# Values copied on VectorE and spread by SBUF-to-SBUF transfers, with unused TensorE products ahead of the first scores

## The chip, the cores and the metric

One NeuronCore of a Trainium2 chip. The metric is device time in microseconds of one execution of the whole program; the median of three runs is taken.

## The reference

```python
x = x + einsum('bct,bcd->bdt', x, weights[conditions])       # layer 0, x: (128, 32, 256) f32
# layer 1: attention over a paged cache, H=8 heads of q, G=4 of k and v, HD=32, blocks of 16 keys
q, k, v = x @ Wq.T, x @ Wk.T, x @ Wv.T                        # q, k: rms norm, then rotary by pos
pos = kv_lens[:, None] + arange(32)
blk = block_tables[b, pos // 16]; off = pos % 16
k_blocks = k_blocks.at[blk, :, off, :].set(k)                 # new rows go into the cache first,
v_blocks = v_blocks.at[blk, :, off, :].set(v)                 # for all 128 sequences
k_all, v_all = k_blocks[block_tables], v_blocks[block_tables]
allowed = (kpos <= pos) & (kpos > pos - 128)                  # window of 128 keys
p = softmax(where(allowed, q @ k_all.T * SCALE, -inf))
x = x + (p @ v_all) @ Wo.T
```

Two sequences may name the same cache block, so every sequence's new keys and values must be in place before any sequence's blocks are read.

## The kernel before

The 128 sequences of 32 rows are 32 tiles of 128 rows (4 sequences each). A first part works tile by tile through layer 0, the projection to K and V and then to Q; GpSimd scatters the new rows into `new_rows`, they are read back, merged by VectorE into copies of the written blocks (`lay_back`), and stored as `updated_k` and `updated_v`. The attention then takes two tiles (a group of 8 sequences, 128 cache blocks of 8 KB for K and as many for V) at a time: GpSimd gathers the blocks from the cache, then those that were updated over them. VectorE turns K and V blocks in 32x32 squares; TensorE turns V once more (`turn_v`) and ScalarE copies that out of PSUM (`keep_v`), so that keys lie on the partitions. Each tile is two stages `j`; on TensorE a stage is `attend(j-4)`, `score(j)`, `turn_v(j-1)`, `turn_p(j-2)` and, every second one, the output projection. All engines run in program order with semaphores, and the attention cannot begin until the first updated blocks have been stored and gathered.

Of the kernel before, what the change touches and what calls it, by code (L numbers as in the profile page):

```python
# [27 lines left out]
ALU = mybir.AluOpType  # L28
ACT = mybir.ActivationFunctionType
AX = mybir.AxisListType  # L30
# [25 lines left out]
CH = KEYS // 2  # L56
NW = WR * B
# [10 lines left out]
def constants():  # L68

    p = np.arange(P)  # L70
    key_slot, key_off = np.arange(KEYS) // BLOCK, np.arange(KEYS) % BLOCK
# [31 lines left out]
def build(nc, at, x, cond, table, kv_lens, l0_w, wq, wk, wv, wo, q_scale, k_scale, k_blocks, v_blocks, consts, out):  # L103
    with ExitStack() as ctx:
# [76 lines left out]
        DIAG = SQ[:, 0:512]  # L181
        TABS = [region(27648 + 1024 * i, NT * HD).rearrange("p (j d) -> p j d", d=HD) for i in range(4)]
# [3 lines left out]
        def spare(at_, n):  # L186
# [19 lines left out]
        VT = [region(14336, BW), region(6144, BW)]  # L206
# [3 lines left out]
        VR = [region(25088 + 1024 * i, 1024) for i in range(2)]  # L210
        ON = [region(27136 + D * i, D) for i in range(2)]
        AT = [region(27648 + D * i, D) for i in range(2)]
        Y = [region(28160 + D * i, D) for i in range(2)]
# [13 lines left out]
        P_PS, V_PS, Y_PS = PS[4:6], PS[6], PS[7][:, 0:D]  # L227
# [31 lines left out]
        kt_set, vt_set, q_scaled, qt_set, lower_set, mask_set, repeat_set = (sem(n) for n in (  # L259
            "kt_set", "vt_set", "q_scaled", "qt_set", "lower_set", "mask_set", "repeat_set"))  # L260
        scored, lowest, probs, p_turned, p_kept, v_turned, v_kept = (sem(n) for n in (
            "scored", "lowest", "probs", "p_turned", "p_kept", "v_turned", "v_kept"))
# [7 lines left out]
        KEY_STEPS = ((9, 18), (19, 25), (26, 30), (31, None))  # L270

        QC, QN = 8, NT // 8
        Q_FIRST = 5
# [34 lines left out]
        def _(sp):  # L308
# [35 lines left out]
            with sp.Fori(0, NG) as g:  # L344
                for b2 in range(2):
                    sp.wait_ge(y_set, 2 * g + b2 + 1)
                    sp.dma_start(out_tiles[bass.ds(2 * g + b2, 1)].rearrange("o p t -> p (o t)"),
                                 Y[b2]).then_inc(y_sent[b2], 16)
# [5 lines left out]
        def _(pool):  # L354
# [33 lines left out]
            def put_rows(n):  # L388

                pool.wait_ge(k_scaled, n + 1)  # L390
                for j in range(*KEY_CHUNKS[n]):
                    pool.indirect_dma_start(new_rows, bass.IndirectOffsetOnAxis(row_idx[:, j:j + 1], 0), ROW[:, j, :], None,  # L392
                                            bounds_check=NW * BLOCK - 1, oob_is_err=False).then_inc(rows_out, 16)

            for q in range(8):
                if q % 2 == 0:
                    add_eye(q // 2)
                w_diag(q)
                if q == 5:
# [4 lines left out]
                    pool.wait_ge(lhs_tok_set, 1)  # L404
# [4 lines left out]
            pool.wait_ge(row_set, 1)  # L409
            pool.wait_ge(rows_filled, 16)  # L410
            for n in range(KC):
                put_rows(n)
# [56 lines left out]
            def asked(n):  # L469
                return n // 2 + 2, (keys, values)[n % 2]  # L470

            for n in range(NT - 2):
                if n >= 2:
                    g, (buf, got, cache, new) = asked(n - 2)
                    if g < NG:
                        gather_new(g, buf, got, new)
                g, (buf, got, cache, new) = asked(n)
                if g < NG:
                    if n % 2 == 0:
                        pool.wait_ge(kt_set, n + 2)  # L480
                    else:
                        pool.wait_ge(vt_set, n + 1)
                    gather_cache(g, buf, got, cache)

                pool.wait_ge(qt_set, n + 1)
                pool.wait_ge(q_rstd, (n + 2) // QN + 1)
                scale_q(n + 2)
                mask(n + 2)


        @block.vector
        def _(dve):
# [98 lines left out]
            for s in range(BACK):  # L591
                same = SAME[s % 2]
                link(dve.tensor_scalar(same, ROWS, blk[:, s:s + 1], None, ALU.is_equal))  # L593
                dve.tensor_tensor_reduce(out=SAME_W[s % 2], in0=same, in1=c("writer"), scale=1.0, scalar=0.0,  # L594
                                         op0=ALU.mult, op1=ALU.max, accum_out=match[:, s:s + 1]).then_inc(dve_step, 1)
                steps[0] += 1
            dve.wait_ge(dve_step, steps[0])


            link(dve.tensor_scalar(miss, match, 0.0, SKIP, ALU.is_gt, ALU.mult))  # L600
            link(dve.tensor_tensor(blk[:, 0:SLOTS], blk[:, 0:SLOTS], miss, ALU.add))
            lhs = [a.rearrange("p (s k) -> p s k", k=PADDED) for a in LHS]
            place = c("seq_of_slot").unsqueeze(2).to_broadcast([P, 8, PADDED])
            link(dve.tensor_tensor(lhs[0], blk.unsqueeze(1).to_broadcast([P, 8, PADDED]), place, ALU.mult))
            link(dve.tensor_scalar(miss, match, 0.0, SKIP, ALU.is_equal, ALU.mult))
            link(dve.scalar_tensor_tensor(blk[:, 0:SLOTS], match, -1.0, miss, ALU.add, ALU.add))
            dve.tensor_tensor(lhs[1], blk.unsqueeze(1).to_broadcast([P, 8, PADDED]), place, ALU.mult).then_inc(lhs_set, 1)

            per_off = [P, WR, BLOCK]
            dve.wait_ge(over_ps, 1)  # L610
            dve.tensor_tensor(row_of.rearrange("p (j o) -> p j o", o=BLOCK), c("off").unsqueeze(1).to_broadcast(per_off),
                              rep_row.unsqueeze(2).to_broadcast(per_off), ALU.add).then_inc(dve_step, 1)
            steps[0] += 1
            link(dve.tensor_scalar(lost, PS[6][:, 64:64 + WR * BLOCK], 0.0, SKIP, ALU.is_gt, ALU.mult))
            link(dve.tensor_tensor(row_of, row_of, lost, ALU.add))

            for by, wide, bit, at_, to in ((8, 39, 3, row_of, row_shifted), (4, 35, 2, row_shifted, row_of),
                                           (2, 33, 1, row_of, row_shifted), (1, T, 0, row_shifted, row_of)):
                link(dve.tensor_tensor(lost[:, 0:wide], at_[:, by:by + wide], at_[:, 0:wide], ALU.subtract))
                link(dve.scalar_tensor_tensor(to[:, 0:wide], lost[:, 0:wide], bits[:, bit:bit + 1], at_[:, 0:wide],  # L620
                                              ALU.mult, ALU.add))
            dve.tensor_tensor(LHS_TOK.rearrange("p (s t) -> p s t", t=T), row_of[:, 0:T].unsqueeze(1).to_broadcast([P, TPS, T]),
                              c("seq_in_tile").unsqueeze(2).to_broadcast([P, TPS, T]), ALU.mult).then_inc(lhs_tok_set, 1)

# [28 lines left out]

            rope_keys(0)
            dve.wait_ge(row_ps, 1)
            dve.tensor_copy(row_idx, PS[6][:, 128:128 + NT]).then_inc(row_set, 1)

# [13 lines left out]
            def rotate_q(n):  # L671
                tiles = slice(QN * n, QN * (n + 1))
                qt = q3[:, tiles, :].rearrange("p j (h d) -> p j h d", d=HD)
                ta, tb = (a.rearrange("p (j h d) -> p j h d", j=QN, h=H) for a in (TA, TB))
                wide = [P, QN, H, HD]
                dve.wait_ge(q_squared, n + 1)
                dve.tensor_reduce(ss, SQ.rearrange("p (h d) -> p h d", d=HD), AX.X, ALU.add).then_inc(q_summed, 1)
                dve.tensor_tensor(ta, qt, COS_Q[:, tiles, :].unsqueeze(2).to_broadcast(wide), ALU.mult).then_inc(dve_step, 1)
                for half in range(2):
                    dve.tensor_tensor(tb[:, :, :, HALF * half:HALF * (half + 1)],  # L680
                                      qt[:, :, :, HALF * (1 - half):HALF * (2 - half)],
                                      SIN_Q[:, tiles, HALF * half:HALF * (half + 1)].unsqueeze(2).to_broadcast([P, QN, H, HALF]),
# [5 lines left out]
                dve.reciprocal(RSTD_Q[:, QN * H * n:QN * H * (n + 1)], sd).then_inc(q_rstd, 1)  # L688
# [19 lines left out]
            for n in range(Q_FIRST + 1, QC):  # L708
                rotate_q(n)
# [5 lines left out]
            def turn(buf, turned, got, done, g, p, half):  # L715
# [3 lines left out]
                dve.transpose(turned[p][:, cols].rearrange("p (g k o) -> p g o k", g=G // 2, o=BLOCK),  # L719
                              buf[p][:, cols].rearrange("p (g o d) -> p g o d", g=G // 2, d=HD)).then_inc(done, 1)  # L720
# [35 lines left out]
            def stage(n, m, i):  # L756

                b2, p, loop = m % 2, m // 2 % 2, not isinstance(n, int)
                new, more = loop or n < NT, loop or (n < NT and (m % 2 == 0 or n + 1 < NT))
                g = 2 * i + p  # L760
                turn_args = ((VG, VT, v_in, vt_set, g, p), (KG, KT, k_in, kt_set, g + 1, 1 - p))[b2]
                for c_ in range(2):
                    j, m8 = 2 * n + c_, (2 * m + c_) % 8
                    if more:
                        turn(*turn_args, c_)
# [10 lines left out]
                    if c_ == 1 and (loop or 3 <= n):  # L776
                        sent = 16 * (g - 2 if b2 == 0 else g - 1)
                        add_res(n - 3, 1 - b2, sent if loop or n >= 5 else None)

            for half in range(2):  # L780
# [11 lines left out]
        def _(act):  # L792
# [37 lines left out]
            for j in range(NT):  # L830
# [8 lines left out]
                if j == 8:  # L839
# [17 lines left out]
            def root_q(n):  # L857

                act.wait_ge(q_summed, n + 1)
# [293 lines left out]
```

## Time and profile before

| | |
|---|---|
| median of 3 runs | 434.88 us (434.51 to 442.21) |
| the profiled execution's own time | 434.47 us |
| its span in the profile | 432.6 us |
| busy: TensorE / VectorE / ScalarE / GpSimd | 342.9 / 345.5 / 270.9 / 222.6 us |
| TensorE's granted clock, mean of the span | 0.898 |

Times of rows are microseconds from the span's start. The busy time of an engine is a sum over stages with different limits, so it is read by stretches: the first part up to about 108 us, the turn-over of the new rows from there to about 174 us, and the attention after it. An idle engine that is not the last to be waited for costs nothing. A busy TensorE is not one at its peak: a matmul takes longer at a lower granted clock.

### The profile page before, as it was taken

To read this page: it belongs to the slowest core of one execution; us is meant where nothing else is said; L and a number is where in the kernel's file an instruction comes from. 1 tells how busy PE (TensorE), PEld (TensorE's weight loads), DVE (VectorE), ACT (ScalarE), POOL (GpSimd) and SP (SyncE) were. 2 spreads that over 40 slices of the span, in tenths; PEclk is the share of its full clock that TensorE was granted. 3 is DMA by queue.
4 is the path that set the end of the run, shared out by engine and by line. 5 is a ranking of instruction groups with operands and counts; after the bars stand their busy time and mean duration, and the time that the engine had idled before them with its cause. 6 is when DMAs were issued, how large, how long until landed. Compare 5 with 4: busy or idle time off the path is not lost.

```text
span 432.6 us, 13047 instructions
## 1 busy us (share of the span) xinstructions
PE 342.9 (79%) x5032; PEld 261.8 (61%) x5032; DVE 345.5 (80%) x637; ACT 270.9 (63%) x869; POOL 222.6 (51%) x247
## 2 busy tenths in 40 slices
PE   0399989996041003599999999999999999999996
PEld 0177878875030001377777777777777777777774
DVE  3999976899225992866798999989898998989842
ACT  1357677645010120575788888888888887888882
POOL 1323388777800104544575767667575766756200
PEclk9999999999758555555999999999999999999998
DMA  5999396122599546322234342333334343342101
GB/s 172 270 428 323 114 379 240 50 78 78 156 290 354 185 175 230 124 72 70 78 105 141 101 133 85 114 126 118 118 89 132 100 128 99 104 143 68 48 25 38
DMA packets 39894, 63.61 MB, mean 147 GB/s; under 512 B 12827, under 2 KB 34235, under 8 KB 35424
## 3 DMA queue, kind: packets, MB, share of 16 engines
q0 software_dynamic: 11760, 33.16, 23.7%
q1 hardware_dynamic: 21376, 17.59, 13.0%
q10 hardware_dynamic: 6736, 12.58, 8.9%
q8 instruction: 12, 0.20, 0.2%
q14 instruction: 10, 0.08, 0.1%
HBM read 93.08 MB, written 21.50 MB: 265 GB/s over the span
## 4 chain that ended last, share of the span: by engine, by line
PE 56%; DVE 16%; DMA 10%; POOL 9%; issue 7%; SPq 1%; ACT 1%; POOLq 0%; DVEq 0%
PE bank L1080 16%; PE bank L1046 12%; PE bank L1058 8%; PE bank L1067 8%; PE bank L1090 8%; POOL new_rows L392 7%; DMA arena<-new_rows 5%; PE bank L1038 4%; DVE arena L697 2%; DMA arena<-in_v_blocks,ints 2%; POOL arena L384 1%; DMA arena<-updated_v,ints 1%; DMA consts<-in_consts 1%; DVE arena L594 1%; DVE arena L593 1%
## 5 line engine op out<-in xcount | busy, mean ns | idle before, releaser
L719 DVE STREAM_TRANSPOSE arena<-arena 128x1024 f32<-128x1024 f32 x64 | 120.8, 1890 | 9.5 <-DMA arena<-updated_v,ints 9.5
L896 ACT ACTIVATE arena<-bank,arena 128x176 f32<-128x176 f32 x256 | 99.7, 405 | 17.6 <-DVE arena L727 17.6
L727 DVE TENSOR_REDUCE arena<-bank 128x2 f32<-128x352 f32 x128 | 59.9, 507 | 29.6 <-PE bank L1046 29.6
L1080 PEld LDWEIGHTS bank<-arena 88*64 88x64 f32 x2048 | 67.2, 142 | 14.3 <-issue 10.8
L1080 PE MATMUL bank<-arena 88*64 88x32 f32 x2048 | 74.4, 227 | 0.8 <-DVE arena L742 0.2
L903 ACT ACTIVATE arena<-bank 88x512 f32<-88x512 f32 x128 | 69.0, 589 | 3.1 <-PE bank L1058 3.1
L440 POOL TENSOR_SCALAR arena<-consts,small 128x176 f32<-128x176 f32 x32 | 28.2, 881 | 67.9 <-PE bank L1046 67.8
L909 ACT ACTIVATE arena<-bank 88x512 f32<-88x512 f32 x64 | 38.0, 594 | 39.6 <-PE bank L1067 39.3
L1046 PE MATMUL bank<-arena 32*64 32x176 f32 x1024 | 57.2, 341 | 0.0
L896 ACT ACTIVATION_READ_ACCUMULATOR arena<-bank,arena 128x1 f32 x256 | 52.9, 207 | 0.0
L1067 PE MATMUL bank<-consts,arena 128*88 128x128 f32 x256 | 43.5, 296 | 7.8 <-DVE arena L719 7.7
L1038 PE MATMUL bank<-arena 32*128 32x352 bf16 x128 | 21.7, 334 | 35.1 <-DVE arena L719 33.7
L1024 PE MATMUL bank<-wq_t,q_rows 128*128 128x256 f32 x128 | 31.0, 403 | 21.5 <-ACT q_rows L855 21.4
L1058 PE MATMUL bank<-consts,arena 64*88 64x64 f32 x1024 | 43.7, 228 | 0.0
L392 POOL DMA_INDIRECT new_rows<-arena,ints x32 | 37.8, 1182 | 9.6 <-issue 9.6
L1024 PEld LDWEIGHTS bank<-wq_t,q_rows 128*128 128x128 f32 x128 | 25.4, 202 | 26.8 <-ACT q_rows L855 23.0
L1058 PEld LDWEIGHTS bank<-consts,arena 64*88 64x88 f32 x1024 | 33.8, 125 | 12.7 <-issue 12.7
L1046 PEld LDWEIGHTS bank<-arena 32*64 32x64 f32 x1024 | 34.3, 140 | 11.9 <-issue 11.2
L1067 PEld LDWEIGHTS bank<-consts,arena 128*88 128x88 f32 x256 | 25.9, 128 | 25.4 <-issue 16.8
L1090 PE MATMUL bank<-wo_t,arena 128*128 128x256 f32 x128 | 36.8, 411 | 1.3 <-DVE arena L754 1.3
L954 PE MATMUL bank<-arena,q_rows 128*128 128x256 f32 x128 | 33.7, 388 | 0.0
L697 DVE COPY_PREDICATED arena<-bank,arena 128x2048 f32<-128x2048 int32 x6 | 14.2, 2409 | 20.3 <-DMA arena<-new_rows 20.3
(137 smaller groups left out, 530.2 us busy)
## 6 DMA issues: line engine op xcount, KB each, us to landing
x_res<-in_x SPq DMA_DIRECT2D x4, 1024.0 KB, 8.5
out<-arena SPq DMA_DIRECT2D x32, 128.0 KB, 1.7
arena<-new_rows SPq DMA_DIRECT2D x3, 1024.0 KB, 15.4
arena<-new_rows ACTq DMA_DIRECT2D x3, 1024.0 KB, 18.2
updated_k<-arena SPq DMA_DIRECT2D x3, 1024.0 KB, 9.8
updated_v<-arena ACTq DMA_DIRECT2D x3, 1024.0 KB, 6.1
consts<-in_consts SPq DMA_DIRECT2D x1, 885.5 KB, 5.0
l_rows<-q_rows SPq DMA_DIRECT2D x1, 512.0 KB, 3.0
```

The lines of the kernel that those rows point to most:

```text
L392: pool.indirect_dma_start(new_rows, bass.IndirectOffsetOnAxis(row_idx[:, j:j + 1], 0), ROW[:, j, :], None, bounds_check=NW * BLOCK - 1, oo ...
L719: dve.transpose(turned[p][:, cols].rearrange("p (g k o) -> p g o k", g=G // 2, o=BLOCK), buf[p][:, cols].rearrange("p (g o d) -> p g o d", ...
L727: ins = dve.tensor_reduce(NMAX[m][:, 2 * r:2 * r + 2], S_PS[2 * c_ + r][:, 0:2 * KEYS].rearrange("p (y k) -> p y k", k=KEYS), AX.X, ALU.min)
L896: ins = act.activation(PR[c_][:, u, :], S_PS[2 * c_ + r][:, KEYS * y:KEYS * (y + 1)], ACT.Exp, bias=NMAX[m][:, u:u + 1], scale=-1.0, accum ...
L903: ins = act.activation(PT[m % 4][0:CH, 512 * x:512 * (x + 1)], P_PS[x][0:CH, :], ACT.Copy)
L1024: ins = pe.matmul(PS[2 + j % 4][:, 0:D], XT[j][:, P * half:P * (half + 1)], WQ_T[:, D * half:D * (half + 1)], start=(half == 0), stop=(hal ...
L1038: pe.matmul(S_PS[2 * c_ + r][:, 0:2 * KEYS].rearrange("p (y k) -> p y k", k=KEYS), REPEAT[rows, :], MASK[n2][rows, :].unsqueeze(1).to_broa ...
L1046: ins = pe.matmul(S_PS[2 * c_ + r][64 * x:64 * (x + 1), KEYS * y:KEYS * (y + 1)], QT[n2][rows, 64 * g:64 * (g + 1)], keys_of(KT[p], g, n2) ...
L1058: ins = pe.transpose(P_PS[x][0:CH, at_:at_ + 64], PR[m % 2][rows, u, CH * ch:CH * (ch + 1)], ident[rows, 64 * x:64 * (x + 1)])
L1067: ins = pe.transpose(V_PS[0:CH, P * (2 * x + ch):P * (2 * x + ch + 1)], keys_of(VT[p], 2 * y + x, n2)[:, CH * ch:CH * (ch + 1)], ident)
L1080: ins = pe.matmul(O_PS[c_][64 * x:64 * (x + 1), 64 * y + HD * r:64 * y + HD * (r + 1)], PT[m % 4][0:CH, at_:at_ + 64], VR[n2][0:CH, from_: ...
L1090: ins = pe.matmul(Y_PS, AT[b2][:, P * y:P * (y + 1)], WO_T[:, D * y:D * (y + 1)], start=(y == 0), stop=(y == 1))
```

## The change

V no longer goes through a VectorE transpose, a TensorE transpose and a ScalarE copy. `lay_v` copies the gathered V block on VectorE with its axes reordered, and the SyncE queue spreads it by eight SBUF-to-SBUF transfers a group into the layout that `attend` reads. The order of the keys inside a group is changed to match (`constants`, `keys_of`). The halves of a K turn are now one a tile in place of two in every second tile. TensorE runs 32 products of 512 columns whose result nobody reads, in four bursts of 8, after Q's projection. In the first part, the scatter of the new rows begins earlier on GpSimd, the search for matching blocks is moved behind the first keys on VectorE, V's read-back waits for two of K's three, and the last 8 of Q's 32 tiles are normed and rotated in parts of two inside the first four tiles of the attention.

```diff
+            def stay_busy(count):
+                for _ in range(count):
+                    pe.matmul(PS[6][:, :], ident, CST[:, 0:512], start=True, stop=True)
+            pe.wait_ge(idx_set, 2)
+            stay_busy(8)
+            pe.wait_ge(rows_back[0][ORDER[0]], 16)
+            stay_busy(8)
+            pe.wait_ge(laid, WR)
+            stay_busy(8)
+            for j in range(WR):
+                pe.wait_ge(upd_k_stored[j], 16)
+            stay_busy(8)
...
-            def turn_v(m):
-                y, n2, p = m % 2, m // 2 % 2, m // 4 % 2
-                for x in range(2):
-                    for ch in range(2):
-                        ins = pe.transpose(V_PS[0:CH, P * (2 * x + ch):P * (2 * x + ch + 1)],
-                                           keys_of(VT[p], 2 * y + x, n2)[:, CH * ch:CH * (ch + 1)], ident)
-                ins.then_inc(v_turned, 1)
...
-            def keep_v(v, m):
-                act.wait_ge(v_turned, v + 1)
-                act.activation(VR[m // 2 % 2][0:CH, 512 * (m % 2):512 * (m % 2 + 1)], V_PS[0:CH, :], ACT.Copy).then_inc(v_kept, 1)
...
+            def lay_v(g, p, half):
+                dve.wait_ge(v_in[p], 16 * (g - p) + 32)
...
+                dve.tensor_copy(V_LAID[p].rearrange("p (o c g d) -> p c o g d", o=OFFS, c=2, d=HD)[:, half, :, :, :],
+                               VG[p].rearrange("p (g o d) -> p o g d", g=G, d=HD)[:, OFFS * half:OFFS * (half + 1), :, :]).then_inc(v_laid, 1)
...
+            def spread(g, p):                                 # SyncE
+                sp.wait_ge(v_laid, 2 * g + 2)
+                if not isinstance(g, int) or g >= 2:
+                    sp.wait_ge(summed_o, 4 * g - 4)
+                for b2 in range(2):
+                    for rg in range(TPS):
+                        first = T * rg + PADDED * b2
+                        to = 1024 * b2 + 2 * P * rg
+                        sp.dma_start(VR[p][0:CH, to:to + 2 * P], V_LAID[p][first:first + SLOTS, :]).then_inc(v_spread[p][b2], 16)
...
             def score(j, m):
...
+                            if g == 3 and r == 1 and (not isinstance(j, int) or j >= 3):
+                                pe.wait_ge(p_kept, j - 2)
...
                     pe.wait_ge(p_kept, j - 3)
-                    pe.wait_ge(v_kept, j - 2 if m % 2 == 0 else j - 3)
+                    if m % 2 == 0:
+                        pe.wait_ge(v_spread[1 - m // 4][m // 2 % 2], 64 * (i + m // 4))
                     attend((m - 4) % 8)
...
             for n in range(4):                                # VectorE
                 stage(n, n, 0)
+                rotate_q(Q_AHEAD + n)
...
                 if q == 5:                                    # GpSimd, between layer 0's weights
-                    pool.wait_ge(lhs_set, 1)
...
+                    pool.wait_ge(row_set, 1)
+                    pool.wait_ge(rows_filled, 16)
+                    put_rows(0, 3)
                 if q == 6:
-                    get_base(ORDER[1])
-                    get_base(ORDER[2])
+                    put_rows(3, 7)
...
-                if n == Q_FIRST:                              # ScalarE
-                    act.wait_ge(rows_out, 16 * NT)
+                if n == Q_FIRST + 1:
+                    act.wait_ge(rows_back[0][ORDER[1]], 16)
                     for j in ORDER:
                         act.dma_start(*read_back(j, 1)).then_inc(rows_back[1][j], 16)
```

## Rows read from the trace of the kernel before

**Rows 1.** Busy time by stretch: PE, PEld, DVE, ACT, POOL, PEclk, DMA, GB/s
```profile
170.00:190.00 20.00, 12.38 (x131) 8.10 (x132) 12.97 (x18) 10.22 (x39) 12.52 (x16) 0.50 0.34 103
210.00:420.00 210.00, 209.20 (x4026) 158.12 (x4018) 189.30 (x362) 178.47 (x614) 128.34 (x154) 1.00 0.34 105
```

**Rows 2.** Groups of instructions by shape, 210 to 420 us
```profile
L719 DVE STREAM_TRANSPOSE arena<-arena 128x1024 f32<-128x1024 f32 x54 | 102.1, 1891 | 0.0
...
L1067 PE MATMUL bank<-consts,arena 128*88 128x128 f32 x224 | 35.7, 282 | 0.0
L909 ACT ACTIVATE arena<-bank 88x512 f32<-88x512 f32 x56 | 33.2, 594 | 31.5 <-PE bank L1067 31.3
```

**Rows 3.** The chain of waits, 110 to 176 us: start, length, what
```profile
116.21 20.01 DMA arena<-new_rows
...
143.77 6.96 DVE arena L697 x3
...
174.29 1.90 DVE arena L719
```

More of the change, by code:

```diff
@@ L56 @@
 CH = KEYS // 2
+OFFS = BLOCK // 2
 NW = WR * B
@@ L209, in build @@
         QT = [region(24576 + D * i, D) for i in range(2)]
-        VR = [region(25088 + 1024 * i, 1024) for i in range(2)]
+        VR = [region(6144, BW), region(25088, BW)]
         ON = [region(27136 + D * i, D) for i in range(2)]
         AT = [region(27648 + D * i, D) for i in range(2)]
-        Y = [region(28160 + D * i, D) for i in range(2)]
+        Y = [region(1408 + D * i, D) for i in range(2)]
         QS = [region(30208 + D * i, D) for i in range(2)]
@@ L258, in build @@
         v_in = [sem(f"v_in{i}") for i in range(2)]
[L259 to L262, printed above, removed]
+        kt_set, v_laid, q_scaled, qt_set, lower_set, mask_set, repeat_set = (sem(n) for n in (
+            "kt_set", "v_laid", "q_scaled", "qt_set", "lower_set", "mask_set", "repeat_set"))
+        scored, lowest, probs, p_turned, p_kept = (sem(n) for n in (
+            "scored", "lowest", "probs", "p_turned", "p_kept"))
+        v_spread = [[sem(f"v_spread{i}{b2}") for b2 in range(2)] for i in range(2)]
         inverted, summed_o, divided, at_set, y_done, y_set = (sem(n) for n in (
@@ L269, in build, with q_part, q_buffers @@
         KC = len(KEY_CHUNKS)
-        KEY_STEPS = ((9, 18), (19, 25), (26, 30), (31, None))
-        QC, QN = 8, NT // 8
-        Q_FIRST = 5
+        KEY_STEPS = ((9, 12), (17, 24), (25, 28), (29, None))
+        Q_PARTS = tuple((j, j + 4) for j in range(0, 24, 4)) + tuple((j, j + 2) for j in range(24, NT, 2))
+        Q_FIRST, Q_AHEAD, QC = 4, 6, len(Q_PARTS)
+        def q_part(j):
+            return next(n for n, (a, b) in enumerate(Q_PARTS) if a <= j < b)
+        def q_buffers(n):
+            a, b = Q_PARTS[n]
+            return [buf[:, 0:D * (b - a)] for buf in ((SQ, TA, TB) if n < Q_AHEAD else (WQ_T, TA_LATE, TB_LATE))]
         def table_parts(cos_tab, sin_tab, g0):
@@ L343, in _, with store @@
             out_tiles = out.rearrange("(j s) c t -> j (s c) t", s=TPS)
-            with sp.Fori(0, NG) as g:
+            def spread(g, p):
+                sp.wait_ge(v_laid, 2 * g + 2)
+                if not isinstance(g, int) or g >= 2:
+                    sp.wait_ge(summed_o, 4 * g - 4)
                 for b2 in range(2):
-                    sp.wait_ge(y_set, 2 * g + b2 + 1)
-                    sp.dma_start(out_tiles[bass.ds(2 * g + b2, 1)].rearrange("o p t -> p (o t)"),
-                                 Y[b2]).then_inc(y_sent[b2], 16)
+                    for rg in range(TPS):
+                        first = T * rg + PADDED * b2
+                        to = 1024 * b2 + 2 * P * rg
+                        sp.dma_start(VR[p][0:CH, to:to + 2 * P], V_LAID[p][first:first + SLOTS, :]).then_inc(v_spread[p][b2], 16)
+            def store(n, b2):
+                sp.wait_ge(y_set, n + 1)
+                sp.dma_start(out_tiles[bass.ds(n, 1)].rearrange("o p t -> p (o t)"), Y[b2]).then_inc(y_sent[b2], 16)
+            spread(0, 0)
+            spread(1, 1)
+            store(0, 0)
+            with sp.Fori(1, NG // 2) as i:
+                for p in range(2):
+                    spread(2 * i + p, p)
+                    store(4 * i + 2 * p - 3, 1)
+                    store(4 * i + 2 * p - 2, 0)
+            for n in range(NT - 3, NT):
+                store(n, n % 2)
             for b2 in range(2):
@@ L386, in get_base, with put_rows @@
                                             bounds_check=CACHE - 1, oob_is_err=False).then_inc(base_in[j], 16)
-            def put_rows(n):
-                pool.wait_ge(k_scaled, n + 1)
-                for j in range(*KEY_CHUNKS[n]):
+            def put_rows(a, b):
+                for j in range(a, b):
+                    for n in range(KC):
+                        if j == KEY_CHUNKS[n][0]:
+                            pool.wait_ge(k_scaled, n + 1)
                     pool.indirect_dma_start(new_rows, bass.IndirectOffsetOnAxis(row_idx[:, j:j + 1], 0), ROW[:, j, :], None,
@@ L403, in _ @@
                     pool.wait_ge(tables_q, 4)
-                    pool.wait_ge(lhs_tok_set, 1)
                     get_base(ORDER[0])
-                if q == 6:
-                    get_base(ORDER[1])
-                    get_base(ORDER[2])
[L409 to L412, printed above, removed]
+                    get_base(1)
+                if q == 5:
+                    pool.wait_ge(row_set, 1)
+                    pool.wait_ge(rows_filled, 16)
+                    put_rows(0, 3)
+                if q == 6:
+                    put_rows(3, 7)
+            pool.wait_ge(lhs_set, 1)
+            get_base(0)
+            put_rows(7, NT)
             def gather_cache(g, buf, got, cache):
@@ L465, in _ @@
             gather_new(1, VG, v_in, upd[1])
-            def asked(n):
-                return n // 2 + 2, (keys, values)[n % 2]
             for n in range(NT - 2):
[L473 to L483, printed above, removed]
+                g = n // 2 + 2
+                if n % 2 == 0 and g < NG:
+                    pool.wait_ge(kt_set, n + 2)
+                    gather_cache(g, *keys[:3])
+                if n % 2 == 1 and g < NG:
+                    gather_new(g, KG, k_in, upd[0])
+                    gather_new(g, VG, v_in, upd[1])
                 pool.wait_ge(qt_set, n + 1)
-                pool.wait_ge(q_rstd, (n + 2) // QN + 1)
+                pool.wait_ge(q_rstd, q_part(n + 2) + 1)
                 scale_q(n + 2)
                 mask(n + 2)
+                if n % 2 == 0 and g < NG:
+                    pool.wait_ge(v_laid, n + 2)
+                    gather_cache(g, *values[:3])
         @block.vector
@@ L588, in _ @@
                 dve.tensor_tensor(*part, ALU.mult).then_inc(tables_q, 1)
[L591 to L597, printed above, removed]
@@ L600, in _ @@
[L600 to L605, printed above, removed]
@@ L606, in _ @@
[L606 to L621, printed above, removed]
@@ L652, in rope_keys @@
                 dve.wait_ge(k_scaled, n + 1)
+            dve.wait_ge(tables_k, 4)
+            dve.wait_ge(tables_q, 4)
             rope_keys(0)
+            per_off = [P, WR, BLOCK]
+            dve.wait_ge(over_ps, 1)
+            dve.tensor_tensor(row_of.rearrange("p (j o) -> p j o", o=BLOCK), c("off").unsqueeze(1).to_broadcast(per_off),
+                              rep_row.unsqueeze(2).to_broadcast(per_off), ALU.add).then_inc(dve_step, 1)
+            steps[0] += 1
+            link(dve.tensor_scalar(lost, PS[6][:, 64:64 + WR * BLOCK], 0.0, SKIP, ALU.is_gt, ALU.mult))
@@ new lines, in _ @@
+            link(dve.tensor_tensor(row_of, row_of, lost, ALU.add))
+            for by, wide, bit, at_, to in ((8, 39, 3, row_of, row_shifted), (4, 35, 2, row_shifted, row_of),
+                                           (2, 33, 1, row_of, row_shifted), (1, T, 0, row_shifted, row_of)):
+                link(dve.tensor_tensor(lost[:, 0:wide], at_[:, by:by + wide], at_[:, 0:wide], ALU.subtract))
+                link(dve.scalar_tensor_tensor(to[:, 0:wide], lost[:, 0:wide], bits[:, bit:bit + 1], at_[:, 0:wide],
+                                              ALU.mult, ALU.add))
@@ L655, in _ @@
+            dve.tensor_tensor(LHS_TOK.rearrange("p (s t) -> p s t", t=T), row_of[:, 0:T].unsqueeze(1).to_broadcast([P, TPS, T]),
+                              c("seq_in_tile").unsqueeze(2).to_broadcast([P, TPS, T]), ALU.mult).then_inc(lhs_tok_set, 1)
             dve.wait_ge(row_ps, 1)
             dve.tensor_copy(row_idx, PS[6][:, 128:128 + NT]).then_inc(row_set, 1)
+            for s in range(BACK):
+                same = SAME[s % 2]
+                link(dve.tensor_scalar(same, ROWS, blk[:, s:s + 1], None, ALU.is_equal))
+                dve.tensor_tensor_reduce(out=SAME_W[s % 2], in0=same, in1=c("writer"), scale=1.0, scalar=0.0,
+                                         op0=ALU.mult, op1=ALU.max, accum_out=match[:, s:s + 1]).then_inc(dve_step, 1)
+                steps[0] += 1
@@ new lines, in _ @@
+            dve.wait_ge(dve_step, steps[0])
+            link(dve.tensor_scalar(miss, match, 0.0, SKIP, ALU.is_gt, ALU.mult))
+            link(dve.tensor_tensor(blk[:, 0:SLOTS], blk[:, 0:SLOTS], miss, ALU.add))
+            lhs = [a.rearrange("p (s k) -> p s k", k=PADDED) for a in LHS]
+            place = c("seq_of_slot").unsqueeze(2).to_broadcast([P, 8, PADDED])
+            link(dve.tensor_tensor(lhs[0], blk.unsqueeze(1).to_broadcast([P, 8, PADDED]), place, ALU.mult))
+            link(dve.tensor_scalar(miss, match, 0.0, SKIP, ALU.is_equal, ALU.mult))
@@ L658, in _ @@
+            link(dve.scalar_tensor_tensor(blk[:, 0:SLOTS], match, -1.0, miss, ALU.add, ALU.add))
+            dve.tensor_tensor(lhs[1], blk.unsqueeze(1).to_broadcast([P, 8, PADDED]), place, ALU.mult).then_inc(lhs_set, 1)
             for n in range(1, KC):
@@ L671, in rotate_q @@
             def rotate_q(n):
-                tiles = slice(QN * n, QN * (n + 1))
+                a, b = Q_PARTS[n]
+                tiles, j = slice(a, b), b - a
+                sq, ta, tb = q_buffers(n)
                 qt = q3[:, tiles, :].rearrange("p j (h d) -> p j h d", d=HD)
-                ta, tb = (a.rearrange("p (j h d) -> p j h d", j=QN, h=H) for a in (TA, TB))
-                wide = [P, QN, H, HD]
+                ta, tb = (buf.rearrange("p (j h d) -> p j h d", j=j, h=H) for buf in (ta, tb))
+                wide = [P, j, H, HD]
                 dve.wait_ge(q_squared, n + 1)
-                dve.tensor_reduce(ss, SQ.rearrange("p (h d) -> p h d", d=HD), AX.X, ALU.add).then_inc(q_summed, 1)
+                dve.tensor_reduce(ss[:, 0:H * j], sq.rearrange("p (h d) -> p h d", d=HD), AX.X, ALU.add).then_inc(q_summed, 1)
                 dve.tensor_tensor(ta, qt, COS_Q[:, tiles, :].unsqueeze(2).to_broadcast(wide), ALU.mult).then_inc(dve_step, 1)
@@ L707, in _ @@
                 lay_back(i)
-            for n in range(Q_FIRST + 1, QC):
-                rotate_q(n)
+            rotate_q(Q_FIRST + 1)
             dve.tensor_copy(REPEAT.rearrange("p (r t) -> p r t", t=T),
@@ L718, in turn @@
                 cols = slice(BW // 2 * half, BW // 2 * (half + 1))
[L719 to L720 removed]
+                dve.transpose(turned[p][:, cols].rearrange("p (g k o) -> p g o k", g=G, o=OFFS),
+                              buf[p][:, cols].rearrange("p (g o d) -> p g o d", g=G, d=HD)).then_inc(done, 1)
+            def lay_v(g, p, half):
+                dve.wait_ge(v_in[p], 16 * (g - p) + 32)
+                if not isinstance(g, int) or g >= 2:
+                    for b2 in range(2):
+                        dve.wait_ge(v_spread[p][b2], 32 * (g - p))
+                dve.tensor_copy(V_LAID[p].rearrange("p (o c g d) -> p c o g d", o=OFFS, c=2, d=HD)[:, half, :, :, :],
+                               VG[p].rearrange("p (g o d) -> p o g d", g=G, d=HD)[:, OFFS * half:OFFS * (half + 1), :, :]).then_inc(v_laid, 1)
             def lowest_of(j, m):
@@ L758, in stage @@
                 b2, p, loop = m % 2, m // 2 % 2, not isinstance(n, int)
-                new, more = loop or n < NT, loop or (n < NT and (m % 2 == 0 or n + 1 < NT))
+                new, more = loop or n < NT, loop or n + 2 < NT
                 g = 2 * i + p
-                turn_args = ((VG, VT, v_in, vt_set, g, p), (KG, KT, k_in, kt_set, g + 1, 1 - p))[b2]
                 for c_ in range(2):
                     j, m8 = 2 * n + c_, (2 * m + c_) % 8
-                    if more:
-                        turn(*turn_args, c_)
+                    if more and c_ == 0:
+                        turn(KG, KT, k_in, kt_set, g + 1, 1 - p, b2)
                     if loop or 2 <= j < NS + 2:
@@ L778, in stage @@
                         add_res(n - 3, 1 - b2, sent if loop or n >= 5 else None)
+                    if not loop and 1 <= n <= 2:
+                        lay_v(n - 1, n - 1, c_)
+                    elif b2 == 1 and (loop or n + 1 < NT):
+                        lay_v(g + 1, 1 - p, c_)
             for half in range(2):
@@ L904, in keep_p, with stage @@
                 ins.then_inc(p_kept, 1)
-            def keep_v(v, m):
-                act.wait_ge(v_turned, v + 1)
-                act.activation(VR[m // 2 % 2][0:CH, 512 * (m % 2):512 * (m % 2 + 1)], V_PS[0:CH, :], ACT.Copy).then_inc(v_kept, 1)
-            def stage(j, m):
+            def stage(j, m, g):
                 loop = not isinstance(j, int)
@@ L914, in stage @@
                     exps(j, m)
-                    keep_v(j, m)
+                if not loop and j % 2 == 1 and j // 2 + Q_AHEAD < QC:
+                    n = j // 2 + Q_AHEAD
+                    root_q(n)
+                    if n + 1 < QC:
+                        square_q(n + 1)
                 if loop or 1 <= j:
@@ L919, in _ @@
             for j in range(8):
-                stage(j, j)
-            with act.Fori(1, NT // 4) as i:
+                stage(j, j, j // 4)
+            with act.Fori(1, NT // 4 - 1) as i:
                 for m in range(8):
-                    stage(8 * i + m, m)
-            stage(NS, 0)
+                    stage(8 * i + m, m, 2 * i + m // 4)
+            for j in range(NS - 8, NS + 1):
+                stage(j, j % 8, j // 4)
         @block.tensor
@@ L1092, in project_o, with stage @@
                 ins.then_inc(y_done, 1)
-            def stage(j, m, n):
+            def stage(j, m, n, i):
                 loop = not isinstance(j, int)
@@ L1125, in _ @@
             for j in range(8):
-                stage(j, j, j // 2)
+                stage(j, j, j // 2, 0)
             with pe.Fori(1, NT // 4) as i:
                 for m in range(8):
-                    stage(8 * i + m, m, 4 * i + m // 2)
+                    stage(8 * i + m, m, 4 * i + m // 2, i)
             for j in range(NS, NS + 6):
-                stage(j, j % 8, j // 2)
+                stage(j, j % 8, j // 2, j // 8)
 def kernel(x, itok_B_1_198, itok_Bx257_0_4111, itok_B_37_3939, L0_cond_weights, L1_cond_Wq, L1_cond_Wk, L1_cond_Wv,
```

78 lines of the change are left out of this document (39 added, 39 removed).

## The prediction

> In the attention TensorE is the limit: it is busy 209.2 of 210 us at full clock [rows 1], and 224 V transposes, four a stage, make that 56 stages of 3.75 us [rows 2]. The change takes the V transposes away, 35.7 us over 56 stages or 0.64 us each, so TensorE alone would need about 3.1 us a stage, 6.2 us a tile. ScalarE loses a 0.59 us copy a stage and stays below that. VectorE is at 189.3 us over 28 tiles, 6.76 us a tile [rows 1]; it swaps a 1.89 us transpose a tile for a copy of as many elements. No row has that copy; I estimate 1.1 us, which leaves 6.0 us a tile. Two engines at nearly the same load, in program order, will not mesh perfectly: I take 3.3 us a stage, 0.45 less, times 60 stages, 27 us.
>
> Ahead of that, the attention starts at 174.3 us, 23.6 us after V was merged at 150.7, and the first K read-back took 20 us, sharing the transfers with V's [rows 3]. An earlier scatter, K read back first and a V store that no longer stands behind Q's last parts should bring the start forward by some 15 us. The start ran at clock 0.50 [rows 1]; warm products give perhaps 8 us there, but Q's last parts, moved into the first four tiles, take about as much on VectorE. Sum: 27 + 15, about 42 us, so 393 us.
>
> Strongest way to the other side: gathered K, now wanted earlier in a tile, and eight more transfers a group on loaded queues arrive late, and every tile waits for them at 8.7 us in place of 7.5, which costs 35 us against 15 won, 455 us.
>
> I predict 393 us, 8 times in 10 between 378 and 412; faster by over 2% 0.92, within 2% 0.05, slower 0.03.

## The result and the profile after

The change made the kernel slower.

| | before | after |
|---|---|---|
| median | 438.54 us (434.51 to 445.63, 4 runs) | 460.98 us (449.64 to 466.59, 4 runs) |
| profiled execution, its span | 434.47, 432.6 us | 449.64, 447.8 us |
| TensorE's granted clock, mean of the span | 0.898 | 0.85 |
| ratio after to before, 95% interval | | 1.038, 1.026 to 1.050 |

The ratio compares only the executions of each kernel that lie near its fastest, so it is smaller than that of the medians.

The page after, with its row of the granted clock in 40 slices of 11.2 us (9 is 90% or more, 5 is half):

```profile
span 447.8 us, 12702 instructions
PE 363.1 (81%) x4840; PEld 269.1 (60%) x4840; DVE 317.6 (71%) x649; ACT 252.8 (56%) x822; POOL 225.6 (50%) x247
PEclk9999999999656999555569979799659699699799
```

The attention begins in slice 16. The clock stays at half in slices 17 to 20 and dips again and again behind slice 23. The same stretches as [rows 1], the last from 230 us, and 210 to 230 us between them; columns PE, PEld, DVE, ACT, POOL (busy us and count), PEclk, DMA share, GB/s:

```profile
170.00:190.00 20.00, 8.76 (x108) 4.70 (x106) 13.56 (x28) 13.84 (x43) 4.87 (x5) 0.68 0.17 35
210.00:230.00 20.00, 20.00 (x250) 14.68 (x249) 15.14 (x33) 12.56 (x41) 10.79 (x12) 0.50 0.54 129
230.00:420.00 190.00, 177.71 (x3284) 133.74 (x3282) 143.63 (x314) 134.35 (x493) 121.29 (x142) 0.86 0.60 152
```

In the loop TensorE is idle for 12.3 of 190 us and the mean clock is 0.86, where [rows 1] had 0.8 of 210 us and 1.00. Ahead of that it is busy without a gap from 210 to 230 us, at a clock of 0.50. The groups that answer to [rows 2], from 230 to 420 us, with two more:

```profile
L754 DVE STREAM_TRANSPOSE arena<-arena 128x1024 f32<-128x1024 f32 x24 | 48.9, 2038 | 9.2 <-DMA arena<-updated_k,ints 9.2
L763 DVE COPY arena<-arena 128x1024 f32<-128x1024 f32 x25 | 17.6, 704 | 0.0
...
L1141 PE MATMUL bank<-arena 88*64 88x32 f32 x1552 | 61.0, 236 | 12.3 <-ACT arena L948 11.3 <-issue 0.7
L948 ACT ACT_TABLE_LOAD x5 | 6.4, 1283 | 0.1
```

1,552 products of the weighted sum, 32 a stage, are 48.5 stages in 190 us: 3.92 us each, where it was 3.75. The copy of V takes 0.70 us where a transpose took 1.89. New are two idle columns, VectorE's for `updated_k` and TensorE's for ScalarE, and five table loads on ScalarE inside the loop. The chain up to the first weighted sum, which answers to [rows 3] (start, length, what):

```profile
113.68 10.52 DMA arena<-new_rows
...
131.36 5.05 ACTq L929
...
144.06 27.47 PE bank L1084 x64
...
186.84 5.72 DMA arena<-arena
192.69 1.92 PE bank L1141 x32
```

K is back after 10.5 us, not 20, but the unused products (L1084) run from 144 to 171.5 us, and the first weighted sum waits until 192.69 us for V's spread; it stood at 186.4 us before.

One of the loop's dips from the timeline of the changed kernel (start, length, engine, line, instruction, idle time ahead of it and what ended it):

```profile
250.98 1.12 PE L1141 MATMUL bank<-arena 88*64 88x32 f32 x32
251.13 1.28 ACT L948 ACT_TABLE_LOAD   x1
251.23 2.05 DVE L754 STREAM_TRANSPOSE arena<-arena 128x1024 f32<-128x1024 f32 x1 [2.09 <-DMA arena<-updated_k,ints]
...
253.15 0.93 DVE L771 TENSOR_REDUCE arena<-bank 128x2 f32<-128x352 f32 x2
...
254.11 0.41 ACT L948 ACTIVATE arena<-bank,arena 128x176 f32<-128x176 f32 x1 [1.70 <-DVE arena L771]
...
255.83 1.92 PE L1141 MATMUL bank<-arena 88*64 88x32 f32 x32 [2.13 <-ACT arena L948]
...
257.68 0.47 PE L1105 MATMUL bank<-arena 32*128 32x352 bf16 x2
```

Read it from the top: VectorE stands 2.09 us before a K turn whose blocks are late; the row minima (L771) come behind that turn, the exponentials (L948) behind the minima; and TensorE waits 2.13 us. Its 32 products took 1.12 us before that wait and 1.92 us after it: the clock has halved. ScalarE's table load lies inside the time that it waits for the minima, so it costs nothing in this dip. Waits of over 1 us like this one stand at 255.8, 286.5, 316.6, 351.1, 381.8 and 413.0 us, about one in each pass of eight stages. Behind five of them the clock is full again after 6.5 to 6.7 us, behind the one at 316.6 us after 17.6 us, with no further wait in between.

### The profile page after: what moved, and what is told of

The parts are those of the page before. It is cut to its first block, busy times and chain, and to the rows that moved or that the text cites. A ratio compares the mean times of both kernels' runs of the same rounds, so it can differ in the third digit from the quotient of the medians.

```text
span 447.8 us, 12702 instructions
## 1 busy us (share of the span) xinstructions
PE 363.1 (81%) x4840; PEld 269.1 (60%) x4840; DVE 317.6 (71%) x649; ACT 252.8 (56%) x822; POOL 225.6 (50%) x247
## 4 chain that ended last, share of the span: by engine, by line
PE 43%; DMA 17%; POOL 13%; issue 10%; DVE 7%; ACT 5%; ACTq 2%; SPq 2%; POOLq 0%; DVEq 0%
PE bank L1141 10%; PE bank L1115 7%; PE bank L1084 6%; PE bank L1151 6%; POOL new_rows L426 5%; DMA arena<-in_v_blocks,ints 5%; PE bank L1128 5%; DMA arena<-updated_k,ints 4%; DMA arena<-in_k_blocks,ints 3%; DMA arena<-new_rows 2%; PE bank L1105 2%; PE bank L1006 2%; ACT arena L948 2%; POOL arena L476 2%; ACTq L929 2%
## 5 line engine op out<-in xcount | busy, mean ns | idle before, releaser
L948 ACT ACTIVATE arena<-bank,arena 128x176 f32<-128x176 f32 x256 | 100.1, 407 | 39.5 <-DVE arena L771 38.5
L955 ACT ACTIVATE arena<-bank 88x512 f32<-88x512 f32 x128 | 68.9, 589 | 62.7 <-PE bank L1128 62.5
L1141 PE MATMUL bank<-arena 88*64 88x32 f32 x2048 | 84.0, 241 | 23.2 <-ACT arena L948 11.3
L1141 PEld LDWEIGHTS bank<-arena 88*64 88x64 f32 x2048 | 76.6, 158 | 40.6 <-issue 25.9
L771 DVE TENSOR_REDUCE arena<-bank 128x2 f32<-128x352 f32 x128 | 60.1, 510 | 54.9 <-PE bank L1115 54.8
L754 DVE STREAM_TRANSPOSE arena<-arena 128x1024 f32<-128x1024 f32 x32 | 64.8, 2031 | 27.1 <-DMA arena<-updated_k,ints 27.1
L948 ACT ACTIVATION_READ_ACCUMULATOR arena<-bank,arena 128x1 f32 x256 | 53.1, 208 | 0.0
L1128 PE MATMUL bank<-consts,arena 64*88 64x64 f32 x1024 | 48.5, 244 | 0.1
L476 POOL TENSOR_SCALAR arena<-consts,small 128x176 f32<-128x176 f32 x32 | 29.7, 929 | 33.5 <-PE bank L1115 33.2
L1151 PE MATMUL bank<-wo_t,arena 128*128 128x256 f32 x128 | 45.4, 487 | 1.3 <-DVE arena L798 1.3
L461 POOL DMA_INDIRECT arena<-updated_v,ints x16 | 15.8, 988 | 50.4 <-DMA arena<-in_v_blocks,ints 39.2
L1151 PEld LDWEIGHTS bank<-wo_t,arena 128*128 128x128 f32 x128 | 26.7, 231 | 7.5 <-DVE arena L786 1.4
L451 POOL DMA_INDIRECT arena<-in_v_blocks,ints x16 | 17.8, 1112 | 24.1 <-DMA updated_v<-arena 13.2
L477 POOL TENSOR_SCALAR arena<-consts,small 128x176 f32<-128x176 f32 x32 | 29.5, 921 | 0.0
L461 POOL DMA_INDIRECT arena<-updated_k,ints x16 | 17.2, 1077 | 23.0 <-DMA arena<-in_k_blocks,ints 20.4
```

What stands on the lines that cost most here:

```text
L476: pool.tensor_scalar(LOWER, c("neg_dist"), lo[:, n:n + 1], 0.0, ALU.add, ALU.max).then_inc(lower_set, 1)
L771: ins = dve.tensor_reduce(NMAX[m][:, 2 * r:2 * r + 2], S_PS[2 * c_ + r][:, 0:2 * KEYS].rearrange("p (y k) -> p y k", k=KEYS), AX.X, ALU.min)
L948: ins = act.activation(PR[c_][:, u, :], S_PS[2 * c_ + r][:, KEYS * y:KEYS * (y + 1)], ACT.Exp, bias=NMAX[m][:, u:u + 1], scale=-1.0, accum ...
L955: ins = act.activation(PT[m % 4][0:CH, 512 * x:512 * (x + 1)], P_PS[x][0:CH, :], ACT.Copy)
L1128: ins = pe.transpose(P_PS[x][0:CH, at_:at_ + 64], PR[m % 2][rows, u, CH * ch:CH * (ch + 1)], ident[rows, 64 * x:64 * (x + 1)])
L1141: ins = pe.matmul(O_PS[c_][64 * x:64 * (x + 1), 64 * y + HD * r:64 * y + HD * (r + 1)], PT[m % 4][0:CH, at_:at_ + 64], VR[p][0:CH, from_:f ...
```

## The experiments

**The kernel before, with less of V's turn on TensorE** (e4_before_quarter_turn).

```diff
-                for x in range(2):
-                    for ch in range(2):
+                for x in range(1):
+                    for ch in range(1):
                         ins = pe.transpose(V_PS[0:CH, ...
```

> The kernel before the change, with three of the four V transposes of a stage left out on TensorE (so V is right for a quarter of its columns only); nothing else differs: no spreads, no new order on GpSimd, no unused products. TensorE's need falls from 3.75 us a stage by three times about 0.14, to 3.3; VectorE's stays 6.76 us a tile, 3.4 a stage. Theory E (a TensorE that is no longer the last engine waits a little now and then, its granted clock falls to 0.5 after that and stays there for a while): the clock falls in the attention, which it did not in the kernel before, and the time goes up or stays, 435 to 465 us. Theory F (the clock falls for another reason that came with the change, such as the load of the spreads, and less work on TensorE is a gain): the clock stays 1.0 in the loop, 3.4 us a stage, about 412 to 420 us.

Measured: 412.96 us (412.88 to 434.31), ratio 0.943 (0.928 to 0.958). From 230 to 400 us of this run:

```profile
230.00:400.00 170.00, 169.07 (x3413) 127.23 (x3410) 164.21 (x319) 153.47 (x546) 111.05 (x134) 1.00 0.37 114
```

Theory F holds: a lighter TensorE is a gain of 5.7% here, and the clock stays at 1.00. In the traced execution a lighter TensorE alone does not cost the clock; but note that TensorE still waits less than 1 us in 170, and that one of the four executions, which was not traced, took 434.31 us at a mean clock of 0.838 (the other three 0.891).

**The change without the 32 unused products** (e3_no_products): the four `stay_busy(8)` become `stay_busy(0)`.

> The changed kernel without the 32 unused products. Theory C (the products hold up the start and buy no clock): the first scores no longer wait until 171.5 us, but VectorE cannot take them before the second group's K is turned at about 170.3 us, so the attention starts some 2 us earlier, the clock is 0.5 until the same point or falls no later than before, and the kernel takes 0 to 5 us less. Theory D (the products keep the clock up in the first stages): without them the first stages run at 0.5 from the start and the kernel takes 3 to 8 us more.

Measured: 460.38 us (449.74 to 461.48), beside 460.98 (449.64 to 466.59) with them. No difference: theory C at its lower end. The products neither cost nor bring what can be measured; with and without them the clock is full again at 231 us.

**The change with V's second gather later on GpSimd** (e1_v_new_late).

```diff
                 if n % 2 == 1 and g < NG:
                     gather_new(g, KG, k_in, upd[0])
-                    gather_new(g, VG, v_in, upd[1])
...
                 mask(n + 2)
+                if n % 2 == 1 and g < NG:
+                    gather_new(g, VG, v_in, upd[1])
```

> The changed kernel, with the gather of the updated V blocks issued on GpSimd behind the odd tile's mask in place of ahead of it; nothing else differs. Theory A (GpSimd's program order bounds the loop: per group K's gather 1.1 us, q and mask 3.0, V's gather 1.1, 6.7 of waiting for it to land, 1.0, q and mask 3.0, about 15.5 us for four stages in all): the wait for V disappears, the masks come in time, TensorE stays busy and at clock 1.0, the loop falls from 3.96 to 3.2 to 3.4 us a stage and the whole kernel to 405 to 425 us. Theory B (the spreads load the transfer queues, so gathered blocks come late wherever the wait stands): the wait moves to VectorE, which then waits for V or K, the clock still dips, and the kernel stays above 440 us.

Measured: 471.05 us (463.02 to 481.73), ratio 1.079 (1.068 to 1.090). GpSimd's wait for V went, and so did most of VectorE's for K (1.6 us from 240 to 400 us, 7.3 in the changed kernel); the kernel got slower all the same. Theory A fell, and B did not hold either. In the traced execution (481.73 us) TensorE's waits inside the passes were now short, 0.45 to 0.67 us, each some 3 us behind a table load, and the clock still dropped within 3 us of each; two of them, of 0.45 us, had no late K ahead of them. One of these drops, and the stretch from 230 to 420 us:

```profile
262.67 1.12 PE L1142 MATMUL bank<-arena 88*64 88x32 f32 x32 [0.67 <-ACT arena L949]
263.73 0.47 PE L1106 MATMUL bank<-arena 32*128 32x352 bf16 x2
264.13 1.45 PE L1116 MATMUL bank<-arena 32*64 32x176 f32 x16
```
```profile
230.00:420.00 190.00, 186.56 (x2866) 137.62 (x2868) 127.65 (x275) 117.65 (x429) 112.35 (x127) 0.69 0.51 133
```

TensorE is idle for 3.4 of 190 us, and its mean clock is 0.69: the five half-clock stretches behind these waits last 16 to 27 us, where most of those of the changed kernel last 6.7 us.

**The change with the spreads cut to an eleventh** (e2_small_spread).

```diff
-                        sp.dma_start(VR[p][0:CH, to:to + 2 * P], V_LAID[p][first:first + SLOTS, :])...
+                        sp.dma_start(VR[p][0:OFFS, to:to + 2 * P], V_LAID[p][first:first + 1, :])...
```

> The changed kernel, with each of the eight spread transfers a group moving 1 of the 11 block slots (8 KB in place of 88 KB), so that the weighted sum reads V for a part of the keys only; semaphores and order are as they were. Theory A (GpSimd's order): V's gather still lies in GpSimd's chain, and only its landing shortens, from 6.7 us towards the 5.3 us of the kernel before; the loop gains about 1.4 us of 15.5 a group, about 20 us in all with the start, and the kernel stays near 430 us. Theory B (the load of the spreads): the loop falls to about 3.2 us a stage and the kernel to 410 us or less.

Measured: 465.58 us (462.08 to 475.6), ratio 1.068 (1.052 to 1.085). K's first gather landed in 4.9 us at the median, 6.3 in the changed kernel, so the spreads do slow the gathers; but the time did not fall. A dip of this run:

```profile
249.69 2.05 DVE L754 STREAM_TRANSPOSE arena<-arena 128x1024 f32<-128x1024 f32 x1 [0.91 <-DMA arena<-updated_k,ints]
...
250.78 1.28 ACT L948 ACT_TABLE_LOAD   x1
...
252.58 0.41 ACT L948 ACTIVATE arena<-bank,arena 128x176 f32<-128x176 f32 x1 [0.52 <-DVE arena L771]
...
254.30 1.65 PE L1141 MATMUL bank<-arena 88*64 88x32 f32 x32 [0.95 <-ACT arena L948]
```

With an eleventh of the spreads' load the clock still falls behind waits of 0.44 to 0.99 us from 240 us on, so that load is not the main cause.

**The change with unused products in every stage** (e5_filled, and e6_filled_late with V's second gather later as well).

```diff
                 elif j < NS + 2:
                     pe.wait_ge(p_kept, j - 2)
+                if loop or 1 <= j < NS + 1:
+                    for _ in range(4):
+                        pe.matmul(PS[6][:, 0:P], ident, CST[:, 0:P], start=True, stop=True)
```

> The changed kernel with four unused products of 128 columns added in each stage on TensorE, where the V transposes stood; nothing reads them, 0.57 us a stage at clock 1.0. Theory E (gaps on TensorE cost the clock): TensorE is the last engine again, its waits shrink, the clock stays at or near 1.0 in the loop, 3.75 to 3.9 us a stage, and the kernel takes 432 to 448 us, less than without the added work. Theory F: the added work only adds, 0.57 to 1.08 us times 64 stages, so 485 us or more.

> The changed kernel with the gather of the updated V blocks behind the odd tile's mask on GpSimd, and the four unused products of 128 columns a stage. Theory E: with no wait left on GpSimd's side and TensorE last, the clock is 1.0 through the loop, 3.7 to 3.8 us a stage, and the kernel takes 425 to 438 us, over 30 us less than the same order without the products. Theory F: 500 us or more.

Measured: 471.63 us (469.72 to 477.01), ratio 1.081 (1.066 to 1.097), and 476.22 us (474.36 to 476.85), ratio 1.088 (1.075 to 1.101). From 230 to 400 us of the first, and two pieces of its chain:

```profile
230.00:400.00 170.00, 169.30 (x3021) 135.69 (x3019) 119.93 (x260) 111.25 (x404) 104.90 (x120) 1.00 0.58 142
```
```profile
297.32 0.76 PE bank L1115 x16
298.07 1.09 PE bank L1177 x8
```

Both theories missed the time. The four products run as eight instructions and take 1.09 us a stage, not 0.57, so the stage takes 4.25 us (1,280 products of the weighted sum are 40 stages in 170 us) and the kernel cannot be faster. What Theory E said of the clock came true in both: with TensorE last again it waits 0.7 us in 170, and the clock is 1.00 through the loop, with the same spreads, gathers and table loads as in the changed kernel. But missing waits are not all of it. At 213.89 us of the first of the two runs TensorE did wait, for V's spread, and the clock stayed:

```profile
213.89 1.13 PE L1141 MATMUL bank<-arena 88*64 88x32 f32 x32 [1.84 <-DMA arena<-arena]
```

The second run has such waits of 1.28 us at 217.89 us and 0.59 us at 227.07 us, also at full clock. Waits as long as these halved the clock of the kernel without the added products. Some 70 us of work (64 times 1.09) cost 19 us of time (4.3% of 438.54).

**What starts the waits**: three runs. The first two put one line ahead of ScalarE's loop, in the changed kernel (e7_table_once) and in the one with V's second gather later (e8_late_table_once); the third (e9_turn_behind, with the later gather too) moves VectorE's K turn.

```diff
+            act.activation(pos[:, 0:1], c("eps"), ACT.Exp)
             with act.Fori(1, NT // 4 - 1) as i:
```
```diff
-                    if more and c_ == 0:
-                        turn(KG, KT, k_in, kt_set, g + 1, 1 - p, b2)
                     if loop or 2 <= j < NS + 2:
                         invert(j - 2, (m8 - 2) % 8)
                     if new:
                         lowest_of(j, m8)
+                    if more and c_ == 0:
+                        turn(KG, KT, k_in, kt_set, g + 1, 1 - p, b2)
```

> The changed kernel with one activation of a single column with Exp just ahead of ScalarE's loop, so that the loop is entered with Exp's table loaded; nothing else differs. Theory T (the table load at the head of each of the loop's six passes holds up the exponentials by 1.28 us, TensorE waits, and its clock falls for some 10 to 25 us): the loads inside the loop are gone, the clock falls less or not at all from 240 us on, and the kernel takes 412 to 435 us, the upper end if the late K gathers of this GpSimd order still make waits. Theory K (VectorE's wait for the K gather, ahead of the row minima, starts it): the loads go, the clock falls as before, and the time stays within 5 us of 450 to 461.

> The changed kernel with the gather of the updated V blocks behind the odd tile's mask on GpSimd, and the one Exp ahead of ScalarE's loop. Theory T: clock 1.0 in the loop, 3.2 to 3.4 us a stage, 408 to 425 us, some 50 us less than this order with the loads. Theory K: 455 us or more.

> The changed kernel with the gather of the updated V blocks behind the odd tile's mask on GpSimd, and on VectorE the turn of K behind the row minima of its stage in place of ahead of them; the table loads stay in ScalarE's loop. Theory K: the minima no longer stand behind a late K, TensorE's waits go, 410 to 430 us. Theory T: the waits after each table load remain and the clock still falls, 450 us or more.

Measured: 462.18 us (455.9 to 464.47), ratio 1.052 (1.035 to 1.070); 475.06 us (469.17 to 485.68), ratio 1.086 (1.070 to 1.103); 468.32 us (459.5 to 472.66). The loads inside the loop are gone in the first two, and TensorE still waits once in most passes, now for K alone. The chain of the second (its traced execution took 485.68 us), 309 to 332 us, and its timeline:

```profile
309.67 1.09 POOL arena L461
...
311.07 8.22 DMA arena<-in_k_blocks,ints
319.35 0.51 issue
320.06 5.42 DMA arena<-updated_k,ints
```
```profile
325.49 2.05 DVE L755 STREAM_TRANSPOSE arena<-arena 128x1024 f32<-128x1024 f32 x1 [3.07 <-DMA arena<-updated_k,ints]
...
328.39 0.41 ACT L949 ACTIVATE arena<-bank,arena 128x176 f32<-128x176 f32 x1 [4.34 <-DVE arena L772]
...
330.11 1.92 PE L1143 MATMUL bank<-arena 88*64 88x32 f32 x32 [3.47 <-ACT arena L949]
```

In the third both remain, and VectorE's wait for K (6.1 us from 240 to 400 us) only moves in front of the next minima. Theories T and K each fell as the only start of the waits: taking one away left the other. A kernel with both taken away was not run.

## Why the prediction was wrong

**The main cause.** The attention lost TensorE's clock. From 230 to 420 us the changed kernel's TensorE waits 12.3 us in all, and the mean granted clock is 0.86: two levels, 1.0 (2.4 GHz) and 0.5 (1.2 GHz), so 28% of 190 us, 53 us, went at half clock. That cost an estimated 22 to 27 us (the 32 products of the weighted sum take 1.92 us at half clock and 1.12 at full; twice the time would be the upper end). Waits and half clock together are 34 to 39 us in 48.5 stages. Take them off and a stage would be 3.1 to 3.2 us. TensorE's own need fell just as the prediction said, from 3.75 us: about 0.6 us a stage were won and 0.7 to 0.8 us lost, which gives the 3.92 us measured.

The attention was also entered at half clock, and stayed there until 231.3 us, where the kernel before was at full clock again at 205.0 us. Between the two traced executions, 15.2 us apart, 6.3 us lie ahead of the first weighted sum and 8.9 us behind it, where 27 us were to be won. The four executions after the change took 449.64, 455.6, 466.36 and 466.59 us at a mean clock of 0.85, 0.83, 0.80 and 0.79: the time follows the clock.

**The step that failed** is the term of "3.3 us a stage". It took TensorE's need at full clock, 3.1 us, saw that two engines in program order would not mesh, and priced that as the waits themselves, 0.2 us a stage. It left out that behind a wait the clock can drop, and that TensorE then works at half speed for much longer than it waited. With the gather of V's updated blocks issued later, for example, a wait of 0.67 us at 262.67 us was followed by 27 us at half clock, without a further wait. In the traced execution of the kernel before, TensorE was the last engine and waited 0.8 us in 210, at a clock of 1.00.

What the runs show of this is as follows. With three of four V transposes left out of the kernel before and nothing else changed, TensorE waited 0.9 us in 170, kept its clock, and the kernel took 412.96 us, 5.7% less. So the saving on TensorE was real: a ratio of 0.94 was reached where no wait came with it. With unused products of 1.09 us added to every stage of the changed kernel, TensorE waited 0.7 us in 170 and the clock was 1.00 from 230 to 400 us, so neither the spreads nor the order of the gathers nor the table loads lower the clock by themselves; a stage took 4.25 us there, 3.16 without the added products. But that run does not show that the waits alone were to blame: a wait of 1.84 us at 213.89 us left its clock at 1.00, while waits of 0.44 to 3.5 us were followed by half clock where the products were missing. Every fall that the traces show in the attention came behind a wait; with the added products a wait was not enough for it, and what in them held the clock was not separated. The kernel before is not free of the loss either: other executions of it took up to 458.35 us at a mean clock of 0.838, and what cost them the clock stays open, since none of them was traced.

The Trainium skill says, in TensorE: Matmul & The Clock Gate, section "What's actually happening", that the default state is throttled and that activity releases the throttle. The runs agree only in part: with the unused products the clock was 1.00 through the loop, but in the changed kernel TensorE worked without a gap from 192.69 to 231.28 us and the clock was 0.50 all the while. The section "HAM oscillation — how this bites in real kernels" of the same page of the Trainium skill tells of a loop in which each pass's wait drops the clock again. That is the picture here, though its waits of some 3 to 5 us are longer than most of those that the clock fell behind here, 0.44 to 3.5 us; the measurement decides.

**What starts the waits** is two things that the change brought, and either is enough. First, K's blocks come late. A K turn's first half now stands a tile earlier in VectorE's order, while the first gather landed in 6.3 us at the median (5.3 before the change) and the second in 5.5 (5.0 before). VectorE waits, and the row minima and exponentials behind it. In the changed kernel itself this was the wait that ended last: the dip at 413.0 us has no table load near it, and in the others the load was over before the minima came. Second, Q's last norms moved into the attention's first tiles, so ScalarE enters its loop with the square root's table, and loads the exponential's again in every pass, 1.28 us. With the loads taken out of the changed kernel it took 462.18 us, and TensorE still waited for K; with VectorE's wait for K mostly gone (GpSimd's gather of V moved behind the mask) it took 471.05 us, and TensorE still waited 0.45 to 0.67 us behind each load, twice with no late K ahead of it. That both together are the whole of it was not shown, since no run had both away. The Trainium skill, in ScalarE activation tables: per-element evaluation and per-set limits, section "Table sets in the compiler and the runtime", says that the loads are placed per block; the trace fits that, with five loads of 1,283 ns, one for each pass seen, where the kernel before had none in its loop.

**The start, 15 us sooner** by the prediction, came 6 us later at the first weighted sum (192.7 us after 186.4). Its first half held: K was back in 10.5 us in place of 20, V was merged by 145.9 us in place of 150.7, and the first gather of V was issued at 151.9 us in place of 161.7. The rest was given back: the sum now also waits for V's copy and for eight spreads, which landed at 192.6 us, and VectorE does Q's last parts in between. This term was off by some 21 us.

**The warm products, "perhaps 8 us"**, a figure that no row showed, gave nothing: without them the kernel took 460.38 us (lowest 449.74), with them 460.98 (lowest 449.64). All 32 ran in one piece from 144 to 171.5 us, because Q's projection ahead of them on TensorE was held up until ScalarE had issued V's read-back. The clock was 1.00 while they ran and 0.50 again from 177 us on, behind a wait of 1.77 us for ScalarE; the wait of 10.87 us for V came after that.

**The other side** was named with its mechanism, gathered K that arrives late, and 455 us, near to what was measured; but it was given 3 chances in 100. That its time came out near is in part luck: it was priced as a wait in every tile, 8.7 us in place of 7.5, against 15 us won at the start. The trace shows 7.8 us a tile, a wait about once in four tiles, the clock as what makes it dear, and 6 us lost at the start.

**Sizes.** VectorE's copy of V, estimated at 1.1 us, took 0.70 us; VectorE was busy 5.9 us a tile (143.6 us in 24.25 tiles), as the 6.0 of the forecast.

**Open** is why some waits cost more than others. With GpSimd's gather of V later, waits of 0.45 to 0.67 us went with a slower kernel (ratio 1.079) than the changed kernel's of mostly 1.3 to 2.1 us (1.038). The traces show that the half-clock stretches behind them are longer, 16 to 27 us in place of mostly 6.7; in the loops of all runs they last 6.5 to 31 us, and what sets their length was not shown.

## What to carry to other kernels

Here a TensorE that was the last engine kept its clock in the loop, and one that had been relieved lost it behind short waits. When a change takes work from it, ask what it will wait for next, and price each wait with the half-clock stretch that may stand behind it, not with its own length. Look at the granted clock by stretches before and after, and at the first instruction that is longer than its twins. When work with another activation function is moved next to a loop, look at which table the loop is entered with.

## What the runs showed of the hardware

- A wait of 0.95 us (at 254.3 us of the run with small spreads) was enough for the clock to halve: in that run TensorE was busy 185.6 of 190 us, more than in the changed kernel (177.7), at a lower mean clock (0.73 against 0.86).
- A wait of 1.84 us, in the run with unused products in every stage, left the clock at 1.00 (the 32 products behind it took 1.13 us).
- In the changed kernel TensorE was busy for 38.6 us without a gap (192.69 to 231.28 us) at a clock of 0.50.
- Four f32 products of 128x128 by 128 columns were eight instructions and took 1.09 us at full clock, where four f32 transposes of V, four instructions, took 0.57 us.
- The transpose of 128x1024 f32 on VectorE took 2.04 us with the new order of its output, 1.89 us with the old.
